# Making the second batch's queries, keys and values beside the first maxima of the attention

**Profiler page.** How to read it: one execution, slowest core, us unless ns; L and a number is a source line. 1 busy time by engine, 2 the same in 40 slices (tenths; PEclk the granted TensorE clock), 3 DMA queues, 4 the chain that set the end, 5 groups by cost and what they waited for, 6 DMA issues and landing times. The chain is left out here.

```text
span 1854.1 us, 38632 instructions
## 1 busy us (share of the span) xinstructions
PE 1748.6 (94%) x14911; PEld 750.5 (40%) x14911; DVE 1602.9 (86%) x1965; ACT 1473.6 (79%) x2757; POOL 383.8 (21%) x561
## 2 busy tenths in 40 slices
PE   5699998979999999999999999999999999899998
PEld 3488776712222222222222222222222222477886
DVE  7466775689999999999999999999999999477665
ACT  3355564629999999999999999999999998656555
POOL 3366552210000000000000000000010000165665
PEclk9799997759999999999999999999999999999999
DMA  4464340220010001000000001000101011174442
GB/s 108 85 130 127 105 113 8 86 102 3 21 35 23 22 24 34 21 22 27 31 21 22 30 28 47 22 30 30 44 22 33 25 42 21 34 141 112 132 133 77
DMA packets 66612, 100.72 MB, mean 54 GB/s; under 512 B 12357, under 2 KB 34374, under 8 KB 65916
## 3 DMA queue, kind: packets, MB, share of 16 engines
q1 hardware_dynamic: 62177, 96.10, 19.6%
q10 hardware_dynamic: 4187, 2.12, 0.4%
q0 software_dynamic: 64, 0.04, 0.0%
HBM read 86.52 MB, written 11.30 MB: 53 GB/s over the span
## 5 line engine op out<-in xcount | busy, mean ns | idle before, releaser
L1270 DVE TENSOR_REDUCE at_mx<-ps 128x1 f32<-128x1024 f32 x1024 | 1167.8, 1216 | 13.3 <-PE ps L1199 13.1
L1158 ACT ACTIVATE at_prob<-ps 128x512 f32<-128x512 f32 x2048 | 1111.1, 596 | 63.4 <-PE ps L1223 42.4
L1235 PE MATMUL ps<-at_prob,vals 128*32 128x256 f32 x8192 | 655.0, 391 | 15.0 <-ACT at_sums L1163 15.0
L1199 PE MATMUL ps<-k_head,q_head 48*128 48x512 bf16 x2048 | 640.3, 388 | 13.2 <-PEq L795 7.0
L1223 PE MATMUL ps<-q_head,k_head 51*128 51x512 bf16 x2048 | 630.2, 382 | 5.0
L1235 PEld LDWEIGHTS ps<-at_prob,vals 128*32 128x32 f32 x8192 | 162.2, 108 | 428.2 <-ACT at_prob L1158 403.5
L684 POOL TENSOR_TENSOR e_part<-e_silu,e_cw 128x512 f32<-128x512 f32 (+1 forms) x208 | 268.0, 1290 | 206.7 <-ACT e_silu L655 99.6
L1223 PEld LDWEIGHTS ps<-q_head,k_head 51*128 51x128 bf16 x2048 | 130.2, 93 | 434.6 <-ACT at_prob L1158 404.5
L697 DVE TENSOR_TENSOR ps<-e_part,ps 128x512 f32<-128x512 f32 (+1 forms) x208 | 144.5, 695 | 147.3 <-POOL e_part L684 144.8
L1088 POOL TENSOR_TENSOR at_mparts<-at_neg,at_zero 128x8 bf16<-128x8 f32 x64 | 12.8, 200 | 1103.7 <-DVE at_neg L1278 1103.7
L655 ACT ACTIVATE e_silu<-ps 128x512 f32<-128x512 f32 (+1 forms) x208 | 124.2, 597 | 123.4 <-PE ps L611 121.5
(11 more groups left out here) (256 smaller groups left out, 1229.2 us busy)
## 6 DMA issues: line engine op xcount, KB each, us to landing
e_cw<-comb_rows SPq DMA_DIRECT2D x80, 256.0 KB, 3.4
e_cw<-comb_rows SPq DMA_DIRECT2D x32, 224.0 KB, 3.3
e_cw<-comb_rows SPq DMA_DIRECT2D x32, 192.0 KB, 3.3
q_head<-q_rows SPq DMA_DIRECT2D x64, 96.0 KB
k_head<-k_rows SPq DMA_DIRECT2D x64, 96.0 KB
e_cw<-comb_rows SPq DMA_DIRECT2D x32, 160.0 KB, 3.0
e_cw<-comb_rows SPq DMA_DIRECT2D x48, 96.0 KB, 2.8
e_cw<-comb_rows SPq DMA_DIRECT2D x32, 128.0 KB, 3.2
```

Source lines behind the costliest of these rows:

```text
L1158: act.activation(prob[:, t % PROBS, c, :], ps[:, S + n % SRING, :], ACT.Exp).then_inc(exped, 1)
L1199: made = pe.matmul(ps[:, M + 2 * (r % MRING) + one, :], q[h % BUFS][HALF:HALF + KR, tile * P:(tile + 1) * P], k[h % BUFS][HALF:HALF + KR, ...
L1235: done_one = pe.matmul(ps[32 * j:32 * j + 32, O, half * HALF_BLK:(half + 1) * HALF_BLK], vals[h % BUFS][:, g, :], prob[:, t % PROBS, j // ...
L1270: dve.tensor_reduce(mx[u % BUFS][:, j // 2, j % 2:j % 2 + 1], ps[:, at:at + 2, :].rearrange("p a t -> p (a t)"), AX.X, ALU.max).then_inc(m ...
```

**Starting point.**

- median of three executions: 1855.23 us
- the profiled execution: span 1854.1 us
- share of the span busy: TensorE, VectorE, ScalarE, GpSimd: 94%, 86%, 79%, 21%
- maxima, L1270 on VectorE: 1024 of 1216 ns, 1167.8 us
- exponentials, L1158 on ScalarE: 2048 of 596 ns, 1111.1 us
- first projection of the stage; first instruction of the attention on TensorE: 310.02 us; 387.20 us
- first maximum; first row of maxima kept; first exponential: 388.25; 411.98; 417.67 us
- store of q or k of one block, issue to landing: 3.2 us
- the twelve issues of head 0's load on SyncE's queue: 371.24 to 378.65 us
- one block's factors turned back on TensorE (L849), last block: 1.97 us
- ends of SyncE's last store issue of the stage and of GpSimd's last part: 386.36; 385.81 us

**Reference program.**

```python
b, s, _ = x.shape                      # 2, 2048; x normalized
q = (x @ wq.T).reshape(b, s, HEADS, HEAD_DIM)   # 16 heads of 8
k = (x @ wk.T).reshape(b, s, HEADS, HEAD_DIM)
v = (x @ wv.T).reshape(b, s, HEADS, HEAD_DIM)
q = _rms_norm(q, q_norm_w); k = _rms_norm(k, k_norm_w)   # over the 8 of a head
q = _apply_rope(q, rope_cos, rope_sin)          # the last 508 tokens of a batch
k = _apply_rope(k, rope_cos, rope_sin)
q = q / math.sqrt(HEAD_DIM)
scores = jnp.einsum('bqhd,bkhd->bhqk', q, k)
attn = jax.nn.softmax(scores.astype(jnp.float32), axis=-1)
out = jnp.einsum('bhqk,bkhd->bqhd', attn, v).reshape(b, s, HIDDEN)
return out @ wo.T
```

**Modification.**

`qkv_phase` now handles the four blocks of the first batch, one of them turned, waits for all their stores and loads head 0. The four blocks of the second batch are made inside `attention_phase` by a new class, `Second`: the first of them (turned) ahead of all maxima, the other three between pairs 2 and 21 of the 26. Rope and norm are multiplied in the other order (the projection, scaled by the norm's weights, is turned by rope, then multiplied by the factors), the factors' product and the splitting move from VectorE to GpSimd and ScalarE, and the buffers lie in tiles of the attention that are free then (the ring of probabilities for the most part).

```diff
-    turned_blocks = [b * BPS + BPS - 1 for b in range(BATCH)]
-    ORDER = turned_blocks + [n for n in range(NB) if n not in turned_blocks]
+    turned_blocks = [BPS - 1]
+    ORDER = turned_blocks + [n for n in range(BPS) if n not in turned_blocks]
+    NQ = len(ORDER)
...
         @block.sync
-            for m in range(NB):
+            for m in range(NQ):
...
-                if m == FIRST_DONE:
-                    for i in range(PARTS):
-                        sp.wait_ge(stored[i], 16 * 2 * len(range(i, m + 1, PARTS)))
-
-                h = m - FIRST_DONE
-                if h == 0:
-                    load_head(sp, q_head[h], k_head[h], q_rows[h], k_rows[h], qk_loaded[h])
+            for i in range(PARTS):
+                sp.wait_ge(stored[i], 16 * 2 * len(range(i, NQ, PARTS)))
+            load_head(sp, q_head[0], k_head[0], q_rows[0], k_rows[0], qk_loaded[0])
...
 # attention_phase, GpSimd
+            second.turn_pool(pool)
+            second.norm_pool(pool, BPS)
+            second.left_pool(pool, BPS)
+            second.norm_pool(pool, BPS + 1)
+            second.last_pool(pool, BPS)
+            second.left_pool(pool, BPS + 1)
+            second.norm_pool(pool, BPS + 2)
+            second.last_pool(pool, BPS + 1)
+            split(0)
+            second.left_pool(pool, BPS + 2)
+            second.norm_pool(pool, BPS + 3)
+            second.last_pool(pool, BPS + 2)
+            second.left_pool(pool, BPS + 3)
+            second.last_pool(pool, BPS + 3)
...
 # attention_phase, ScalarE
+            for m in range(BPS, NB):
+                second.squares_act(act, m)
+                if m >= BPS + 2:
+                    second.part_act(act, m - 2)
+                if m > BPS:
+                    second.keep_spread(act, m - 1)
+                second.root_act(act, m)
+                second.keep_v(act, m)
+                second.widen_act(act, m)
+                if m > BPS:
+                    second.high_act(act, m - 1)
             keep_maxima(0)
+            second.part_act(act, NB - 2)
+            second.keep_spread(act, NB - 1)
+            second.high_act(act, NB - 1)
             for t in range(STEPS):
                 u, g = divmod(t, KT)
+                if t == PROBS - 1:
+                    act.wait_ge(second.stored[0], 16 * 4)
                 exps(t)
+                if t == 3:
+                    second.part_act(act, NB - 1)
...
 # attention_phase, TensorE
             prime(pe, weighed)
+            second.project_pe(pe, BPS)
+            second.exchange_pe(pe)
+            second.mean_pe(pe, BPS)
+            second.values_pe(pe, BPS)
             for r in range(LEAD):
                 for one in range(2):
                     maxima(r, one)
+                second.beside_pe(pe, r)
...
 # attention_phase, VectorE
+            second.sines_dve(dve)
+            second.invert_dve(dve, BPS)
             for r in range(STEPS):
                 reduce(r)
+                second.beside_dve(dve, r)
...
+class Second:
+    PROJECTED = {BPS: -1, BPS + 1: 2, BPS + 2: 8, BPS + 3: 14}
+    LAST_SPREAD = 21
+    QK, TURNED, V, MEAN = (0, 1), (2, 7), 0, 1
...
+    def beside_pe(self, pe, r):
+        for m in range(BPS + 1, NB):
+            at = self.PROJECTED[m]
+            if r == at:
+                self.project_pe(pe, m)
+            if r == at + 1:
+                self.spread_pe(pe, m - 1)
+            if r == at + 2:
+                self.mean_pe(pe, m)
+            if r == at + 3:
+                self.values_pe(pe, m)
+        if r == self.LAST_SPREAD:
+            self.spread_pe(pe, NB - 1)
...
+    def beside_dve(self, dve, r):
+        for m in range(BPS + 1, NB):
+            if r == self.PROJECTED[m] + 4:
+                self.invert_dve(dve, m)
...
+    def high_act(self, act, m):
+        for i in range(2):
+            act.wait_ge(self.normed, 2 * m + i + 1)
+            if m >= BPS + 2:
+                act.wait_ge(self.stored[m % 2], 16 * 2)
+            act.activation(self.parts[m % 2][i][:, 0, :], self.qn[m % 2][:, i, :], ACT.Copy).then_inc(self.part0, 1)
...
+    def norm_pool(self, pool, m):
...
+        for i in range(2):
+            pool.wait_ge(self.spread_kept, 2 * m + i + 1)
+            pool.tensor_tensor(self.qn[m % 2][:, i, :], self.raw[m % 2][:, i, :], self.factor[m % 2][i],
+                               ALU.mult).then_inc(self.normed, 1)
```

More of the change, by code:

```diff
@@ L72, in flat @@
     return a[:] if len(a.shape) == 2 else a[:].rearrange("p c d -> p (c d)")
+QK_SEMS = ("projected", "v_projected", "v_kept", "squared", "meaned", "rooted", "inverted", "widened", "spread",
+           "spread_kept", "normed", "swapped", "cosed", "sined", "roped", "part0", "rest1", "part1", "part2")
 def prime(eng, *sems):
@@ L123, in build @@
         norm_w = sb("norm_w", [P, 2])
+        eps = sb("eps", [P, 1])
         rope = sb("rope", [P, 2, BLK])
@@ L152, in build @@
         qk_stored = [sem(f"qk_stored{i}") for i in range(3)]
-        qkv_phase(nc, sem, ps, xnT, (wqT, wkT, wvT), norm_w, head_mean, swap, rope, ident, v,
+        made = {name: sem("qk_" + name) for name in QK_SEMS}
+        qkv_phase(nc, sem, made, eps, ps, xnT, (wqT, wkT, wvT), norm_w, head_mean, swap, rope, ident, v,
                   q_rows, k_rows, q_head, k_head, qk_loaded, qk_stored)
@@ L160, in build @@
             sums_stored = sem("sums_stored")
+            second = Second(sem, made, xnT, (wqT, wkT, wvT), norm_w, head_mean, swap, rope, ident, v, ps, eps,
+                            q_rows, k_rows)
             late = Late(sem, kept, ps, x, stats, xnT, ident, gateT, logits, rank, combT, comb_rows[1], woT,
@@ L163, in build @@
             attention_phase(nc, sem, kept, ps, v, identb, q_head, k_head, vals, q_rows, k_rows, qk_loaded,
-                            qk_stored, sum_rows, sums_stored, late)
+                            second, sum_rows, sums_stored, late)
             expert_phase(nc, sem, "e3", ps, x, xnT, wgate, wup, wdown, comb_rows[1], late.comb_stored, ident,
@@ L754, in _, with qkv_phase @@
                 sp.wait_ge(stored, 16 * NB)
-def qkv_phase(nc, sem, ps, xnT, weights, norm_w, head_mean, swap, rope, ident, v, q_rows, k_rows,
+def qkv_phase(nc, sem, made, eps, ps, xnT, weights, norm_w, head_mean, swap, rope, ident, v, q_rows, k_rows,
               q_head, k_head, qk_loaded, stored):
[L763 to L767, removed]
-    eps_set = sem("qk_eps_set")
[L769 to L782, removed]
-    turned_blocks = [b * BPS + BPS - 1 for b in range(BATCH)]
-    ORDER = turned_blocks + [n for n in range(NB) if n not in turned_blocks]
-    FIRST_DONE = max(ORDER.index(n) for n in range(BPS))
-    assert FIRST_DONE + BUFS <= NB
-    assert len(turned_blocks) <= 2
+    projected, v_projected, v_kept = made["projected"], made["v_projected"], made["v_kept"]
+    squared, meaned, rooted, inverted = made["squared"], made["meaned"], made["rooted"], made["inverted"]
+    widened, spread, spread_kept, normed = made["widened"], made["spread"], made["spread_kept"], made["normed"]
+    swapped, cosed, sined, roped = made["swapped"], made["cosed"], made["sined"], made["roped"]
+    part0, rest1, part1, part2 = made["part0"], made["rest1"], made["part1"], made["part2"]
+    eps_set = sem("qk_eps_set")
+    turned_blocks = [BPS - 1]
+    ORDER = turned_blocks + [n for n in range(BPS) if n not in turned_blocks]
+    NQ = len(ORDER)
     QK, V, MEAN = 0, 4, 6
@@ L867, in _ @@
                 spread_back(m, 1)
-                if m < NB - 1:
+                if m < NQ - 1:
                     project_v(m + 1)
@@ L952, in _ @@
                                           ALU.add).then_inc(roped, 1)
-            split(NB - 1)
+            split(NQ - 1)
         @block.gpsimd
         def _(pool):
-            for m in range(NB):
+            for m in range(NQ):
                 for i in range(2):
@@ L1068, in attention_phase @@
         prob = tmp.enter_context(nc.sbuf_tensor("at_prob", [P, PROBS, CHUNKS, BLK], F32))
+        second.place(prob[:].rearrange("p a c t -> p (a c t)"), late.scoresT, late.xn, late.oT, late.wide, (late.den, late.inv))
         block = tmp.enter_context(nc.Block())
@@ L1100, in _ @@
             pool.wait_ge(max_zeroed, 1)
+            second.turn_pool(pool)
[12 more added lines that the diff above has]
+            second.last_pool(pool, BPS + 3)
             for u in range(UNITS):
-                split(u)
+                if u:
+                    split(u)
                 h, half = divmod(u, 2)
@@ L1105, in _ @@
                     pool.wait_ge(weighed, head_done(h - 2))
+                    if h - 2 + BUFS == HEADS:
+                        pool.wait_ge(second.v_kept, NB)
                     place(h - 2 + BUFS)
@@ L1130, in _ @@
             prime(sp, sums_stored)
[L1131 to L1134, removed]
+            load(1)
+            second.store_sp(sp, BPS)
+            second.store_sp(sp, BPS + 1)
             place_maxima(0)
+            second.store_sp(sp, BPS + 2)
```

(190 more changed lines are left out.)

15 lines of the change are left out of this document (7 added, 8 removed).

**After the run.** Change in run time: +0.61%.

The changed kernel took 1868.08 us (median of four executions, 1862.39 to 1869.18) beside 1856.28 us of the kernel before on the same chip: a ratio of 1.0061, interval 1.0043 to 1.0079. On a second chip the ratio was 1.0065 (1.0050 to 1.0080). The profiled execution took 1868.5 us with a span of 1866.7 us. The change loses about 12 us; on the second chip the medians, 1868.44 and 1854.78 us, are 13.7 us apart.

A forecast was written before the change was run, and what follows sets the result against it. A dependent chain was taken to bound the changed part, then VectorE's 1024 reductions. First exponential at 55 to 64 us instead of 30.6, less 21.5 from the earlier start: 3 to 12 lost, about 3 regained; 1859 us, between 1846 and 1870.

The forecast's parts named there:

- The stage loses 32 us: Projection stage: one turned block (10.8 us) and three plain ones (7.1 us each) leave it, 32 us in all.
- The load of head 0 holds up the end: End of projection stage: load stands behind the last stores (3.2 us to land); its twelve issues take 7.4 us.
- VectorE's first reduction comes 10 to 13 us after the start: Start of attention: the first reduction waits some 10 to 13 us for the new block's squares, means and root.
- A later block takes 10 to 13.5 us: First 26 pairs: three blocks pass TensorE, ScalarE and GpSimd in turn, 10 to 13.5 us each; six pairs took 7.1.
- the stated 55 to 64: First exponential, from the attention's start: about 55 us (clock mostly full) to 64 us (half) instead of 30.6.
- A full clock at the ramp gives back about 3 us: Ramp behind the first exponential: a full clock there gives back about 3 us.
- The strongest way to the other side: Attention's lead: nearly full clock, 8 us a block, first exponential at 47 us, kernel 1848 us; chance of over 0.2% faster 0.28.

**Why the prediction came out as it did.**

The forecast was 1859 us, slightly slower, in a range of 1846 to 1870 us; 1868.08 us were measured. The direction was right, and the loss of about 12 us was three times the 4 us given as likeliest.

**The main cause of the measured outcome: TensorE paces the first 26 pairs of maxima.** The projection stage became 24.1 us shorter, but the work moved into the 26 first pairs of maxima doesn't fit beside them: the blocks that TensorE handles there take 14.3 us each, where the six pairs of each took 7.1 us alone. TensorE is busy 97 to 98% in those windows, the others at most 55%. TensorE waited for another engine only 0.47 us in such a block. With two thirds of TensorE's added work in these blocks left out, and all work of the other engines kept, a block took 9.7 us and the kernel 1853.6 us instead of 1868.44; with most of GpSimd's splitting left out the blocks stayed at 14.3 us.

**The stage loses 32 us.** It was reckoned from distances of 10.8 and 7.1 us between ScalarE's roots of one block and the next. It came out 24.1 us shorter from mark to mark, with 9.3 us more of standing still at its end (10.8 instead of 1.2 and 1.75), which makes 33.4. About right. The attention began 24.1 us earlier, not 21.5.

**The load of head 0 holds up the end.** The prediction took 3.2 us for the last store and 7.4 us for twelve issues. All engines stood still 10.8 us. With the load issued in the attention instead, the hold fell to 3.3 us, as reckoned, but TensorE then ran its first pieces at a granted clock of 0.50 where it had 0.83, and 5.8 of the 7.5 us went again, 0.56 of that by a wait for head 0. The term was right; what it is worth was less.

**VectorE's first reduction comes 10 to 13 us after the start.** It came at 10.0, but at a clock of 0.83. At 0.50, with head 0 loaded in the attention, it came at 15.6 (0.56 us of that a wait for head 0), so at the half clock the range was too low.

**A later block takes 10 to 13.5 us.** This is the step that failed most: it took 14.3 us. The prediction took this part for a chain through engines that all have room, and let the blocks pass through TensorE, ScalarE and GpSimd in turn. What sets the pace is the sum on TensorE alone. The prediction's prices of the pieces at the half clock were about right: 8.7 and 2 us a block. With the six pairs of maxima, which keep TensorE busy 7.0 of 8 us and so 6.2 of 7.1, they add up to an estimated 16.9 us at the half clock, above the stated 13.5. A run bears the sum out: with one pass instead of three for projections and values, an estimated 3.4 us less, it gives 13.5, and the block took 13.8 at 0.50. The changed kernel stayed below 16.9 with a clock of 0.62 on the mean in the blocks: its means took 1.96 us instead of 3.59 at 0.50, its turning back 1.24 instead of 1.97. So the first exponential came 64.8 us after the start of the attention. That is only 0.8 us outside the stated 55 to 64, by luck, as the upper end stood for the half clock throughout; and it is 5.3 us behind the middle of that span, which was used for the sum.

The page "TensorE: Matmul & The Clock Gate" of the Trainium skill (section "What's actually happening") says that the lower rate is the default and that activity releases it; the trace agrees on the lower rate in the kernel before, but TensorE also stayed at 0.50 while it was busy 96% for 28 us with one pass left of three, and 88% for 29 us in the kernel before. The same page of the Trainium skill (section "Wait — 56ns, not 53.3ns?") gives 426.7 ns from start to start for 512 columns at the lower rate. The trace agrees: projections of the changed kernel began at 388.78, 389.20 and 389.63 us at a clock of 0.50, so 0.42 to 0.43 us apart.

**A full clock at the ramp gives back about 3 us.** This failed too. The clock was 0.50 from 413 to 433 us in the changed kernel, as it was from the first exponential at 417.67 to 424 us in the kernel before. From the first exponential to the second unit's maxima (found after 34 reductions) it took 11.1 us in both traces of the changed kernel, and 11.6 and 12.8 in those of the kernel before, so 0.5 to 1.7 us came back.

**Nothing was expected behind the attention.** The last stretch took 247.3 and 249.1 us instead of 244.5 and 244.8. Some matmuls of 128x512 in the last expert stage take 396 ns instead of 390; that they are the reason isn't shown, and the cause is open.

Put together with measured terms: 24.1 us gained in the stage, 8.7 lost ahead of the first reduction, 24.4 lost from there to the second unit's maxima, 3.5 lost in the last stage, less 0.6 by chance ahead of it all, is 12 us slower. Against the 4 us of the forecast, 5.3 us more had come by the first exponential, mostly in the blocks, about 2 from the ramp and 3.5 from the last stage, and 2.6 less from the start of the attention.

**The strongest way to the other side** needed blocks of 8 us and a nearly full clock. At 9.7 us and 0.50, with two thirds of TensorE's work in the blocks gone, the kernel only drew level (0.9990, interval 0.9978 to 1.0002).

**What to carry to other kernels.**

An engine that looks 12% idle at the half clock is no place to hide work in: add the pieces at the clock granted there to the work that it has already (here 10.7 and 6.2 us at 0.50), and compare the sum over one period with that of the engine that paces it now (7.1 us). Work taken off TensorE, or started earlier, may be paid back in clock, so read the granted clock of the same stretch in both traces before a saving is booked. A load moved behind the last store of a stage can hold up all engines while its issues last: here twelve issues made the stand 7.5 us longer.

**What was not expected of the hardware.**

- The granted clock moved against the work. With the two passes that use low halves left out, the blocks beside the first pairs of maxima ran at 0.50 instead of 0.62, and the sixteen instructions for the means took 3.59 us instead of 1.96. With the attention started 7.5 us earlier, its first pieces ran at 0.50 instead of 0.83. What decides the level isn't settled by these runs, and the second case rests on one trace.
- Some of the matmuls of 128x512 take 390 ns in one kernel and 396 in the other at the same full clock, in both expert stages (390 and 395 in the first), though the change touches neither.
